# Pieces of the value and sum products behind single scores, in the last head group

**Profiler page.** The page is one execution under the profiler, slowest core; times in us unless marked ns, Lnnn a source line. Parts: engine busy times, 40 slices in busy tenths (PEclk is TensorE's granted clock), DMA queues, the critical chain, the costliest instruction groups (busy, mean ns, idle before and its releaser), DMA issues.

```text
span 399.9 us, 9265 instructions; the slowest of 8 cores (395.1 to 399.9 us)
## 1 busy us (share of the span) xinstructions
PE 377.0 (94%) x3738; PEld 168.3 (42%) x3738; DVE 333.3 (83%) x660; ACT 220.5 (55%) x383; POOL 271.1 (68%) x143
## 2 busy tenths in 40 slices
PE   0999999999979999999999999997999999899997
PEld 0454433443323334344433333466654444444444
DVE  1856999999969999999899999679799999887642
ACT  3375344743247777778778777898862422212210
POOL 1073388997756999999989999999772752412520
PEclk9999999999999999999999999999999999999999
DMA  7789988999996550060005100154000422123130
GB/s 209 211 217 249 329 203 277 295 282 319 323 340 183 180 191 2 10 203 2 4 2 151 63 2 2 45 139 138 4 28 2 79 55 62 45 52 79 28 79 26
DMA packets 41418, 51.11 MB, mean 128 GB/s; under 512 B 20112, under 2 KB 30240, under 8 KB 41120
## 3 DMA queue, kind: packets, MB, share of 16 engines
q1 hardware_dynamic: 36736, 33.74, 32.1%
q0 software_dynamic: 4608, 16.78, 12.8%
q10 hardware_dynamic: 32, 0.00, 0.0%
HBM read 29.11 MB, written 9.44 MB: 96 GB/s over the span
## 4 chain that ended last, share of the span: by engine, by line
PE 59%; DVE 19%; POOL 7%; DMA 6%; issue 4%; ACT 3%; ACTq 0%; SPq 0%; DVEq 0%
PE banks L1101 17%; PE banks L1181 7%; PE banks L151 7%; PE banks L153 7%; PE banks L152 7%; DVE maxima L1013 6%; DMA arena<-in_w 5%; POOL arena L415 4%; PE banks L1174 3%; DVE arena L1583 3%; PE banks L655 2%; DVE banks L1031 2%; PE banks L673 2%; PE banks L1187 2%; DMA arena<-in_ctxT 2%
## 5 line engine op out<-in xcount | busy, mean ns | idle before, releaser
L974 ACT ACTIVATE arena<-banks 128x512 f32<-128x512 f32 x256 | 135.7, 608 | 31.5 <-PE banks L1101 30.5
L1101 PE MATMUL banks<-Q_stack,K_stack 98*32 98x512 f16 (+1 forms) x1280 | 98.6, 338 | 2.1 <-issue 1.6
L1013 DVE TENSOR_REDUCE maxima<-banks 128x1 f32<-128x512 f32 x144 | 92.6, 685 | 7.1 <-PE banks L1101 7.0
L546 DVE CUSTOM_DVE_ANT_0 banks<-banks,arena 128x512 f32<-128x512 f32 x112 | 73.7, 722 | 5.9 <-PE banks L704 5.8
L1101 PE MATMUL banks<-K_stack,Q_stack 97*32 97x512 f16 x576 | 65.6, 383 | 1.7 <-DVE maxima L1013 0.9
L1397 POOL TENSOR_TENSOR arena<-arena 128x512 f16<-128x512 f32 x15 | 23.0, 1534 | 51.8 <-ACT arena L1442 42.2
L1101 PEld LDWEIGHTS banks<-Q_stack,K_stack 98*32 98x32 f16 x1280 | 37.6, 96 | 47.8 <-ACT arena L974 28.7
L914 POOL TENSOR_TENSOR arena<-arena 128x1536 f32<-128x1536 f32 (+1 forms) x16 | 51.2, 3203 | 8.5 <-ACT arena L974 8.3
L1181 PE MATMUL banks<-arena,V 128*32 128x512 f32 x384 | 53.4, 593 | 0.0
L920 POOL TENSOR_TENSOR arena<-arena 128x1536 f32<-128x1536 f32 (+1 forms) x15 | 49.6, 3304 | 2.1
L924 POOL TENSOR_TENSOR arena<-arena 128x1536 f32<-128x1536 f32 (+1 forms) x15 | 48.8, 3255 | 2.1
(11 more groups left out here) (151 smaller groups left out, 578.1 us busy)
## 6 DMA issues: line engine op xcount, KB each, us to landing
arena<-in_w POOLq DMA_DIRECT2D x16, 512.0 KB, 11.1
w_spilled<-arena POOLq DMA_DIRECT2D x16, 512.0 KB, 9.0
K_stack<-w_spilled SPq DMA_DIRECT2D x6, 1024.0 KB, 9.2
arena<-in_ctxT SPq DMA_DIRECT2D x8, 512.0 KB, 9.4
K_stack<-arena SPq DMA_DIRECT2D x32, 128.0 KB, 7.9
K_stack<-V SPq DMA_DIRECT2D x16, 128.0 KB, 7.4
arena<-w_spilled SPq DMA_DIRECT2D x2, 1024.0 KB, 13.5
arena<-in_WkT SPq DMA_DIRECT2D x2, 512.0 KB, 5.7
```

The lines of the kernel that those rows point to most:

```text
L546: dve.tensor_tensor_reduce(out=bank, in0=bank, in1=mask_b[:, c * N:(c + 1) * N], scale=1.0, scalar=LOWEST, op0=ALU.add, op1=ALU.max, accum ...
L974: act.activation(probs[u % 2, jj][:, h, :], banks[:, score_bank(SCORES * u + q), :], ACT.Exp).then_inc(exp_done, 1)
L1013: dve.tensor_reduce(maxima[:, g, column:column + 1], bank, AX_X, ALU.max).then_inc(slot_free, 1)
L1101: last = pe.matmul(bank[at:at + W], left(slice(at, at + W)), right, start=True, stop=True)
```

**Timings so far.**

- time, median of 3 runs: 404.18 us (402.94 to 405.67)
- profiled execution: 401.66 us, span 399.9 us on its slowest core
- TensorE matmuls, busy: 377.0 us (94%)
- VectorE, busy: 333.3 us (83%)
- GpSimd, busy: 271.1 us (68%)
- ScalarE, busy: 220.5 us (55%)
- granted TensorE clock of that core: 1.000

**Computes.**

```python
q = heads(layernorm(x) @ Wq.T + bq)        # 16 heads of 32
k, v = heads(ctx @ Wk.T + bk), heads(ctx @ Wv.T + bv)
scores = einsum('bhqw,bhkw->bhqk', q, k) / sqrt(32) - 10000.0 * (1.0 - mask)
p = softmax(scores, axis=-1)
x = x + tanh(g_xattn) * einsum('bhqk,bhkw->bhqw', p, v)
# then: lr = norm(x) @ m1; pick = argmax(lr @ m2 + mb) in each block of 64
# x = x + tanh(g_ffn) * (relu(norm(x) @ w1[pick]) @ w2[pick] + b2)
```

**Change tried.** From the second unit of the last group on, the value product of a tile, 16 matmuls, is issued as two pieces of eight, one for each key tile. Each piece stands behind a score of its own: behind scores 1 and 2, and behind 5 and 6 in even units or 6 and 7 in odd ones. The sum product behind score 4 of the odd units is divided in two likewise, behind scores 4 and 5. The second part of it at the end of a half, over the heads that VectorE added up, moves behind score 7. The matmuls themselves are the same and of the same number. The last unit's own products, behind the loop, are left as they are.

```diff
--- before.py
+++ after.py
@@ -1156,7 +1156,7 @@
             by_columns(banks[:, score_bank(n), :], lambda cols: K[0:ROWS, h, j // ST, g, at + cols.start:at + cols.stop],
                        Q[0:ROWS, g, h, :]).then_inc(scores_ready, 1)
 
-        def values(u, jj):
+        def values(u, jj, tiles=range(2)):
 
             g, p = divmod(u, PAIRS)
             pe.wait_ge(exp_done, SCORES * u + HG * (jj + 1))
@@ -1169,13 +1169,14 @@
                 pe.wait_ge(o_copied, GROUPS)
             if g == GROUPS - 1:
                 begins, ends = (u - LAST_UNIT) % HALF_UNITS == 0, (u - LAST_UNIT) % HALF_UNITS == HALF_UNITS - 1
-                for kt in range(2):
+                for kt in tiles:
                     for h in range(HG):
                         last = pe.matmul(banks[h * W:(h + 1) * W, O_BANK, queries_of(half_of(u))],
                                          V[:, key_tile(u, jj, kt), g * P + h * W:g * P + (h + 1) * W],
                                          probs[u % 2, jj][:, h, kt * HQ:(kt + 1) * HQ],
                                          start=(begins and jj == 0 and kt == 0), stop=(ends and jj == 1 and kt == 1))
-                last.then_inc(pv_done, 1)
+                if 1 in tiles:
+                    last.then_inc(pv_done, 1)
                 return
             for h in range(HG):
                 last = pe.matmul(banks[h * W:(h + 1) * W, O_BANK, :], V[:, 2 * p + jj, g * P + h * W:g * P + (h + 1) * W],
@@ -1188,9 +1189,9 @@
                                  start=start, stop=stop)
             return last
 
-        def sum_half(half, terms, heads_of, start, stop):
-
-            for kt in range(2):
+        def sum_half(half, terms, heads_of, start, stop, tiles=range(2)):
+
+            for kt in tiles:
                 for h in heads_of:
                     tile, row = 2 * kt + h % 2, GROUPS - 1 + h // 2
                     last = pe.matmul(banks[tile * W:(tile + 1) * W, DEN_BANK, queries_of(half)], selector[:, row, :],
@@ -1218,10 +1219,41 @@
                 last = sum_keys(g, quad_sum[g % 2], range(pool_heads(g), HG), g == 0, g == GROUPS - 2)
             last.then_inc(den_done, 1)
 
+        def between_scores(u, q):
+
+            if q in (1, 2):
+                values(u - 1, 0, [q - 1])
+            if u % 2 == 0:
+                if q in (5, 6):
+                    values(u - 1, 1, [q - 5])
+                return
+            quad = u // 2 - 1
+            half, ends, summed = quad % QUADS_OF // 2, quad % 2 == 1, quad >= QUADS - QUADS_OF
+            if q == 4 and not summed:
+                denominators(quad)
+            if q in (4, 5) and summed:
+                if q == 4:
+                    pe.wait_ge(pool_summed, sums_before(quad + 1))
+                    if not ends:
+                        pe.wait_ge(den_copied, half + 1)
+                last = sum_half(half, quad_sum[quad % 2], range(HG // 2), not ends, False, [q - 4])
+                if q == 5 and not ends:
+                    last.then_inc(den_done, 1)
+            if q in (6, 7):
+                values(u - 1, 1, [q - 6])
+            if q == 7 and summed and ends:
+                pe.wait_ge(sum_copied, GROUPS - 1 + half + 1)
+                sum_half(half, quad_sum[(GROUPS - 1) % 2], range(HG // 2, HG), False, True).then_inc(den_done, 1)
+
         for u in range(UNITS):
             todo = items_of[u]
             for q in range(SCORES):
                 scores(u, q)
+                if u > LAST_UNIT:
+                    between_scores(u, q)
+                    if u >= SECOND_HALF:
+                        feed.early(u - SECOND_HALF, q)
+                    continue
                 if u == SPREAD and q == TURN_AT:
                     slot(EVEN)
                 elif u < SPREAD:
...
```

**Effect.** Run time stayed within half a per cent, up by 0.32%.

The change made the kernel slower by a third of a per cent: 404.19 us (22 runs, 403.01 to 407.06) beside 403.55 us of the kernel before (22 runs, 401.77 to 405.67), a ratio of 1.0032 with a 95% interval of 1.0016 to 1.0047. By the ratio that is 1.3 us, 0.6 to 1.9; the medians alone lie 0.6 us apart, the means 1.3 us. Some executions, of kernels with and without the change, had part of their cores at a lower granted clock and took 35 to 57 us longer; the times and ratios here leave these out.

A forecast was written before the change was run, and what follows sets the result against it. In the last head group ScalarE was taken to bound the first half and TensorE the second. A gain of 0.7 us less 0.4 us of cost left 0.3 us: 404.18 becomes 403.9 us, range 402.4 to 405.2 us.

The forecast's parts named there:

- the exponentials and the sums are far enough ahead of the moved pieces: Last head group: what the moved pieces need is ready early enough; the prediction put no cost on it.
- 0.22 us at each of two such places: Value products waiting for the output bank's copy stand one score earlier; TensorE idles 0.88 / 4 us more, up to 0.4 us.
- about 0.7 us: Last head group: part of ScalarE's 3.2 us in nine waits for scores that is recovered and reaches the end.
- That no matmul is added: Last head group: the change only reorders TensorE's stream, so the number of matmuls stays the same.
- The sum of a unit, 3.93 us of TensorE: Last head group: eight scores 1.76, two value products 1.74, half a sum product 0.43 us; ScalarE's unit is 4.16 us.
- That TensorE sets the pace in the second half: Last group's second half: a unit with a turn takes TensorE about 4.5 us, against 4.16 us of ScalarE.
- That ScalarE sets it in the first half: Last group's first half: ScalarE's 4.16 us a unit exceeds TensorE's 3.93 us, so ScalarE sets the pace.
- The strongest way to the other side: TensorE reaches copies and GpSimd's sums too early in each half; four waits of about half a microsecond, about 406 us.

**Why the prediction was wrong, point by point.**

The time that was forecast, 403.9 us, lies 0.3 us from the 404.19 us measured, but the forecast was of a small gain, and the kernel became slower: by a ratio of 1.0032 (1.0016 to 1.0047), about 1.3 us.

The main cause is two places in TensorE's order where it now waits for another engine with no score issued: one is a sum product that moved straight ahead of the product that needs its result, the other the value products that wait for a copied output bank and now stand one score earlier. The cores agree on their size in the stretch from the last transpose of the maxima to the first reduction of the logits, taken less one idle time of TensorE that is there with and without the change. The medians of the cores are 48.67 us before and 49.86 us after. With the late sum product put back the stretch was 49.19 us (one core apart, whose clock fell), with the two value products put back 49.22 us, and with both put back, all other products still divided, 48.57 us. So the first place is worth 0.67 us and the second 0.64 us, and together they are the whole loss of 1.19 us and 0.1 us more. The forecast was 0.7 us of gain less 0.4 us for the second place and nothing for the first; the stretch shows 0.1 us of gain less 0.64 and 0.67 us. The missing gain is as large an error as the missing cost: with either one put right alone the sum would still have been off.

- *The step that failed: "the exponentials and the sums are far enough ahead of the moved pieces".* That looked at what the moved pieces need and not at what needs them. The second part of the sum product went from behind score 4 to behind score 7 of the unit that ends the first half. The next thing in TensorE's order is the turn of the denominators, which needs those sums after VectorE has added them up. Before, three scores (0.22 us each) and a value product (0.87 us) lay between, enough for VectorE's 0.42 us and both hand-overs. After, nothing does: TensorE waited 0.63 us, and ScalarE, left without scores, 1.70 us where its longest such wait had been 0.9 us. The kernel before with this one move alone was 0.7 us longer in the stretch. The order of the calls in the source shows it without a trace. The Trainium skill says in "Trainium Architecture — The Big Picture", under "Inside one NeuronCore", that the engines run side by side and synchronize only through semaphores. The trace agrees at this place, where one engine waits for the other: VectorE's addition began 0.70 us after the start of the sum product's eight matmuls and took 0.42 us, and the matmul that needs it began 0.57 us after that addition did.
- *The size of the copy waits, "0.22 us at each of two such places", up to 0.4 us.* Right in kind, and too small: it is 0.64 us. The two waits went from 0.67 and 0.46 us to 1.07 and 0.83 us, 0.4 us at each. The prediction read only the second of them, as its window began behind the first. It priced the score that is withheld by TensorE's 0.22 us. But ahead of the first wait four scores took 1.23 us before the change and the three that are left took 0.83 us after it, 0.40 us less, which is what the wait grew by: the fourth had itself waited for an exponential (0.28 us, core 5's weight loads). For the second wait the same is likely and was not taken apart.
- *The gain, "about 0.7 us" of ScalarE's waits recovered.* No row stood behind this number, and the stretch shows 0.1 us. Of ScalarE's 3.5 us of waits for scores on core 5 before the change, 1.7 us, the longest of 0.9 us among them, came before the first divided product, and 1.4 us in the second half, where TensorE sets the pace. In the first half, where ScalarE does, there were 0.4 us to win. With both costly moves put back and the rest in pieces the three are 1.7, 1.6 and 0.2 us. That no matmul is added and that pieces take half of what whole products take was right (0.43 us and 0.87 us).
- *The sum of a unit, 3.93 us of TensorE.* It took 0.86 us for a sum product and half of it for each unit. But 0.86 us are the two parts at the end of a half together; elsewhere among the last group's own sums the product is eight matmuls, 0.43 us, so that a unit's share is about 0.2 us. (The text on the kernel before has 16 and 16 matmuls for what is eight and eight.) Nothing of the forecast turns on it.
- *That TensorE sets the pace in the second half: right, and it is what made the wait for the late sum dear.* From 280 to 285 us it was busy all the time before the change. Idle time put into such a stretch goes to the end: 0.63 us of waiting made the stretch 0.7 us longer. That ScalarE sets it in the first half was right too: on core 5 it ran 25 exponentials without a gap, from 264.5 to 276.8 us.
- *The strongest way to the other side, waits for copies and sums "on its full second half", for about 406 us,* was near in kind, as waits on other engines did fall there. It named GpSimd's sums, where it was VectorE's addition, and put about 2 us on it where 1.3 us came.

**What to carry to other kernels.**

When a product is moved later in an engine's order, look at the next instruction behind it that waits for another engine's answer to it: the independent work that lies between them must cover the round trip, here 0.42 us of VectorE and two hand-overs, or the saturated engine idles. Likewise, a product that must wait for another engine is best placed as late as it can be, with the work that feeds others ahead of it. Before putting a gain on finer interleaving, count only the waits of the engine that sets the pace, and only where the change acts: here that was 0.4 us of the 3.5 us on the page, and 0.1 us came.

**What the runs showed of the hardware.**

- TensorE's issue idle time in the last head group differs from core to core of one execution and makes up nearly all of their spread in the stretch: 0 to 1.6 us before, 0 to 2.1 us in the kernel with both moves put back. Taken off, differences of 0.1 us between kernels could be read from a single execution, which the times, with intervals 0.6% wide on 12 runs, could not show.
- That idle time goes with one transfer of instructions. The profile has a DMA queue of kind "instruction" (q8, packets of 16 KB), and one of its packets lands shortly before the place in the stream where the idle time stands, counted from the last transpose of the maxima. In one execution of each of the six kernels, 48 cores in all, 13 had no such idle time over 0.15 us: on all of these the packet had landed by 19.36 us; on the 35 others it landed at 19.37 us or later, up to 21.27 us, and TensorE went on 1.2 to 1.6 us after that. The longest idle time, 2.14 us, goes with the latest packet. So TensorE appears to wait there for its next instructions. No run changed when that packet is sent.
- After such an idle time of 1.93 us TensorE's granted clock was at its lower level (0.50) from 274 to 277 us on one core, and that stretch was 1.5 us longer than on the seven others. After 2.14 us of it on a core of another run the clock stayed at 1.00.
- Dividing a float32 product of sixteen matmuls into two of eight with float16 scores of eight matmuls between them had no cost that the trace shows: 0.43 us for each piece, 0.87 us for the whole.
